# A graph network layer: the plan counted from ramps and one-operand compares in eight pieces, and node halves four groups behind

## The chip, the cores and the metric

The kernel runs on one core of a Trainium2 chip. The metric is the device time of one execution in microseconds, lower is better. One core has TensorE (matmuls and transposes), VectorE, ScalarE, GpSimd and SyncE, which run their own instruction streams and wait for each other on semaphores, and 16 DMA engines that serve the queues of SyncE, ScalarE and GpSimd.

## The reference

`x` has 100000 nodes of 64 numbers. There are 50000 edges, sorted by their receiver `dst`. For every edge, its 64 attributes, its receiver's row and its sender's row go through a two-layer network; the results are summed by receiver; each node's sum and row go through a second network, and the result is added to the row and normalized.

```
edge_in   = concatenate([edges, nodes[receivers], nodes[senders]], axis=-1)   # 50000 x 192
new_edges = relu(edge_in @ We1 + be1) @ We2 + be2                             # hidden width 128
agg       = segment_sum(new_edges, receivers, num_segments=100000)
h2        = relu(concatenate([agg, nodes], axis=-1) @ Wn1 + bn1)
out       = layernorm(nodes + h2 @ Wn2 + bn2)
```

## The kernel before, in words

Edges are worked on in 98 groups of 512 (`EG`), two to a pair `i` (s = 0 and s = 1). Nodes are worked on in 98 halves of 1024 rows (`NPAIRS`). We2 and the aggregate's part of Wn1 are folded into one matrix, so an edge's message has 128 numbers and a record 130 (the receiver's number beside it). Messages are written to HBM (`messages`); a half of nodes reads eight windows of 128 messages each (`load_windows`, L448), one for every 128 nodes, and adds them on TensorE with one-hot matrices (`make_onehots`, L1292; `add_messages`, L815).

For a group of edges, GpSimd gathers rows of `x` by indirect DMAs, 8 to a group at the start (`gather_group`, L589; L597 receivers, L601 senders; in the fast path odd groups need only 4, L606). It waits for the group's ids, which ScalarE lays out (`stage_ids`, L908), and for the turn two groups back, whose buffers it reuses. TensorE then turns the rows (`turn_edges`, L696), ScalarE copies them out of PSUM, TensorE makes the hidden layer (`hide_edges`, L739), ScalarE applies Relu, TensorE makes the messages (`message_edges`, L759), VectorE adds a bias (`make_rec`, L1175) and a DMA stores the records (`store_rec`, L383; by SyncE for the first groups, by ScalarE in the fast path).

Which messages a window holds comes from a **plan**: for every block of 128 nodes, how many edges come before it. VectorE splits every receiver's block number into a high and a low part (`hi16`, `lo16`) and compares them with 0 to 32: `is_hi` is 1 where the high part equals j, `under_lo` is 1 where the low part is under j (`plan_onehot`, L1156, 4 pieces, two tensor-tensor compares each). TensorE multiplies the two for each of 400 columns into one PSUM tile (`plan_count`, L661, 4 pieces of 100 products), and `plan_sum` (L669) turns the counts into starts and sums up flags that say whether the fast path may be taken. SyncE writes the starts to HBM and reads them back into one row (L433, L435), from which it loads the addresses of windows.

The first four groups of edges and the plan form the start. Then every engine chooses the fast path and runs `fast_pairs` (L334) from pair 2. In step t = 2i + s it works on group t and on half h = t - `LAG`, `LAG` = 5: so step (2,0) has edges only, and after the last group (step 97) five halves of nodes are left over. In a step, TensorE's order is written out by hand: turn the group, second layer of the previous half, turn the nodes' rows, hidden layer of the edges, hidden layer of the nodes, add messages, edges' messages, add messages, second layer. A pair's odd step takes its receivers from windows of `x` (`load_receivers`, L464, tile `xwin`, which ScalarE rounds in `halve_receivers`, L1044) and not by gathers. SyncE's queue in a step is: addresses, a wait for stored messages, the next half's windows, ids or receivers of the next pair, the next half's `x`. The fast path is open only where no window needs messages of a group later than `KNOWN_GROUPS` allows for (`limit`).

Of the kernel before, what the change touches and what calls it, by code (L numbers as in the profile page):

```python
# [14 lines left out]
P = 128  # L15
# [8 lines left out]
U = 4  # L24
# [4 lines left out]
def gnn_resnorm(nc, x, src, dst, edges, we1, be1, we2, be2, wn1, bn1, wn2, bn2, out):  # L29
# [23 lines left out]
    LAG = 5  # L53
    KNOWN_GROUPS = LAG - 3
# [4 lines left out]
    PLAN_PARTS = 4  # L59
    assert EROWS * ECOLS == E and N <= PLAN * PLAN * P and NPAIRS == EG and E + P <= EG * GROUP  # L60
# [18 lines left out]
    with ExitStack() as ctx:  # L79
# [23 lines left out]
        count_to = sb("count_to", [EROWS, PLAN + 1], BF16)  # L103
        count_i = sb("count_i", [EROWS, PLAN + 1], I32)
        is_hi = sb("is_hi", [EROWS, ECOLS, PLAN], BF16)
        under_lo = sb("under_lo", [EROWS, ECOLS, PLAN + 1], BF16)
# [90 lines left out]
        ps_under = ps_node[0:PLAN, 0:PLAN + 1]  # L197
# [13 lines left out]
        plan_iota = sem("plan_iota")  # L211
        plan_onehots = sem("plan_onehots")
        plan_counted = sem("plan_counted")
# [118 lines left out]
        LAST = (NPAIRS - 1 + LAG) // 2  # L332
# [68 lines left out]
        def _(sp):  # L401
# [23 lines left out]
            for i, s in ((0, 0), (0, 1), (1, 0)):  # L425
                store_rec(sp, i, s)
# [9 lines left out]
              .then_inc(starts_in, 16)  # L436
            sp.wait_ge(starts_in, 16)
            sp.wait_ge(pad_out, 16)

            def fast():  # L440
# [49 lines left out]
                def step(i):  # L490
                    for s in range(2):
# [5 lines left out]
                        if s == 0 and not (isinstance(i, int) and i > EPAIRS + 1):  # L497
                            sp.wait_ge(rec_out[1], 16 * (i - 1) + 16 * (isinstance(i, int) and i == EPAIRS + 1))
                            sp.sem_inc(sp_passed, 1)
                        elif s == 1 and not (isinstance(i, int) and i > EPAIRS):  # L500
                            sp.wait_ge(rec_out[0], 16 * i)
                            sp.sem_inc(sp_passed, 1)
                        if load_next:
                            load_windows(h + 1, first, s, not half_is(i, s, 0))
# [5 lines left out]
                        if load_next:  # L510
                            load_x(h + 1, s, not half_is(i, s, 0))
# [148 lines left out]
        def _(pe):  # L660
            def plan_count(c):  # L661

                pe.wait_ge(plan_onehots, 2 * c + 2)
                for e in range(c * ECOLS // PLAN_PARTS, (c + 1) * ECOLS // PLAN_PARTS):
                    mm = pe.matmul(ps_under, is_hi[:, e, :], under_lo[:, e, :],  # L665
                                   start=(e == 0), stop=(e == ECOLS - 1))
                mm.then_inc(plan_counted, 1)

            def plan_sum():  # L669
                pe.wait_ge(plan_under, 1)  # L670
# [143 lines left out]
            def fast():  # L814
                def add_messages(i, s, w):  # L815
                    h = 2 * i + s - LAG
                    if w == 0:
                        pe.wait_ge(windows_in[1 - s], 16 * BLOCKS * (i - 2 + s))
                        pe.wait_ge(onehot_made, h + 1)
                    for b in range(U):  # L820
                        mm = pe.matmul(ps_nh2[w][:, :].rearrange("p (u b r) -> p b u r", u=U, b=U)[:, b, :, :],  # L821
                                       windows[:, 1 - s, U * w + b, 0:H],
                                       onehot[:, 1 - s, U * w + b, :].rearrange("p (u r) -> p u r", u=U),
# [3 lines left out]
                def step(i):  # L827
                    for s in range(2):
# [12 lines left out]
                        if nodes_too:  # L841
                            pe.wait_ge(x_in[1 - s], 32 * (i - 2 + s))
                            turn_x(h, 1 - s, first)
# [63 lines left out]
        def _(act):  # L907
# [113 lines left out]
            for e, t in enumerate((dst, src)):  # L1021
                e = 1 - e
                by_pair = t[0:(EG - 2) * GROUP].rearrange("(q s r) -> s q r", s=2, r=GROUP)
                for s in range(2):
# [6 lines left out]
                              t[(EG - 1) * GROUP:E].rearrange("(g r) -> g r", g=1)).then_inc(more_ids_in, 16)  # L1031
            stage_ids(2, 0, 1)
            act.wait_ge(warmed, 1)
# [9 lines left out]
            def fast():  # L1043
# [10 lines left out]
                def step(i):  # L1054
                    for s in range(2):
# [23 lines left out]
                        if has_half(i, s, -2):  # L1079
                            store_half(h - 2, 1 - s)  # L1080
# [45 lines left out]
        def _(dve):  # L1126
# [6 lines left out]
            dve.memset(ones[:, :], 1.0).then_inc(plan_step, 1)  # L1133
            dve.wait_ge(plan_step, 3)
# [17 lines left out]
            dve.tensor_copy(lo16[:, :], blk_lo[:, :]).then_inc(plan_step, 1)  # L1152
            dve.tensor_reduce(faults[0:EROWS, 0:1], in_order[:, :], AX_X, ALU.max).then_inc(faults_made, 1)
            dve.wait_ge(plan_step, 9)
# [32 lines left out]
            plan_onehot(0)  # L1187
# [27 lines left out]
            plan_onehot(1)  # L1215
            plan_onehot(2)
# [10 lines left out]
            dve.wait_ge(plan_under, 1)  # L1227

# [3 lines left out]
            dve.tensor_tensor(over[:, 1, :], ps_starts, limit[:, :], ALU.subtract).then_inc(plan_step, 1)  # L1232
            dve.wait_ge(plan_step, 11)
# [190 lines left out]
```

## Time and profile before

| | us |
|---|---|
| median of 3 runs | 951.24 |
| lowest and highest of them | 949.9 and 951.61 |
| the profiled execution | 951.49 |
| its span in the trace | 949.6 |
| TensorE busy in the span | 889.2 |
| VectorE busy | 791.7 |
| GpSimd busy | 637.7 |
| ScalarE busy | 447.0 |

The trace is of one execution. Its span is what the instructions cover; 1.9 us of the execution's time lie around it. Busy times say how much an engine does, not what ends the kernel; for that the chain of waits and the timeline are read by stage. PEclk is the granted clock of TensorE: 0.50 is 1.2 GHz and 1.00 is 2.4 GHz, and a value between them is a stretch with both.

### The profile page before, as it was taken

The page shows a single profiled execution, that of the slowest core. Times are in us where ns is not written, and L with a number is a line of the kernel's source. Part 1 is how long each engine was busy: PE and PEld are TensorE (multiplying, and loading weights), DVE is VectorE, ACT ScalarE, POOL GpSimd, SP SyncE. Part 2 cuts the span into 40 slices and gives each one's busy share as a digit, 9 for nine tenths or more (in the row PEclk, how much of TensorE's full clock was granted, in tenths as well). Part 3 has the DMA queues.
Part 4 walks back from the last instruction along what each step waited for, and adds up shares of the span by engine and source line. Part 5 has one row for each costly group of instructions (what it writes and reads, how often), then busy time and mean ns, then how long its engine had stood idle before and what let it go on. Part 6 is the DMA issues. An engine that isn't in the chain of part 4 may idle for free.

```text
span 949.6 us, 30795 instructions
## 1 busy us (share of the span) xinstructions
PE 889.2 (94%) x8161; PEld 800.6 (84%) x8161; DVE 791.7 (83%) x2784; ACT 447.0 (47%) x888; POOL 637.7 (67%) x612
## 2 busy tenths in 40 slices
PE   0486999999999999999999999999999999999985
PEld 0365899998998998998998989989989989989984
DVE  7803698898888988888988888889889888889887
ACT  0112455555554545545555545555455455555432
POOL 6876677677677667677677776777776776777300
PEclk9876999999999999999999999999999999999998
DMA  3126799889898898898898888898988988988862
GB/s 76 28 62 160 178 223 229 222 220 239 224 227 229 220 232 222 219 236 223 223 228 224 229 226 227 212 242 220 230 224 221 234 226 219 230 225 222 202 163 85
DMA packets 382846, 194.26 MB, mean 205 GB/s; under 512 B 186314, under 2 KB 360450, under 8 KB 382818
## 3 DMA queue, kind: packets, MB, share of 16 engines
q1 hardware_dynamic: 252439, 110.33, 48.5%
q10 hardware_dynamic: 111306, 64.04, 22.4%
q0 software_dynamic: 19072, 19.57, 10.2%
q8 instruction: 12, 0.20, 0.1%
q14 instruction: 17, 0.13, 0.0%
HBM read 142.00 MB, written 51.80 MB: 204 GB/s over the span
## 4 chain that ended last, share of the span: by engine, by line
PE 90%; DVE 3%; issue 2%; DMA 1%; POOL 1%; ACT 1%; SPq 0%; ACTq 0%; DVEq 0%
PE ps_nh L821 19%; PE ps_new L793 17%; PE ps_nh L785 10%; PE ps_msg L766 10%; PE ps_s L717 7%; PE ps_eh L734 5%; PE ps_node L775 4%; PE ps_eh L754 3%; PE ps_eh L748 3%; PE ps_er L705 3%; PE ps_s L748 2%; PE ps_er L726 2%; PE ps_s L707 1%; PE ps_node L665 1%; PE ps_eh L736 1%
## 5 line engine op out<-in xcount | busy, mean ns | idle before, releaser
L597 POOL DMA_INDIRECT edge_recv<-in_x,gather_ids x204 | 215.0, 1054 | 126.3 <-PE ps_s L707 73.1
L601 POOL DMA_INDIRECT sender<-in_x,gather_ids x204 | 227.9, 1117 | 64.1 <-issue 51.3
L606 POOL DMA_INDIRECT edge_recv<-in_x,gather_ids x188 | 192.8, 1025 | 60.9 <-issue 60.2
L821 PE MATMUL ps_nh<-onehot,windows 128*128 128x128 f32 x1568 | 216.3, 281 | 0.0
L821 PEld LDWEIGHTS ps_nh<-onehot,windows 128*128 128x128 f32 x1568 | 189.9, 191 | 11.9
L793 PE MATMUL ps_new<-wn_sb,nhid 128*128 128x64 f32 x1568 | 196.6, 269 | 0.7
L990 ACT ACTIVATE nhid<-ps_nh,bn_c 128x512 f32<-128x512 f32 x196 | 134.4, 687 | 129.5 <-PE ps_nh L821 128.2
L793 PEld LDWEIGHTS ps_new<-wn_sb,nhid 128*128 128x128 f32 x1568 | 190.2, 192 | 1.7 <-ACT nhid L990 1.6
L1252 DVE TENSOR_TENSOR y<-ps_new,xt 128x512 f32<-128x512 f32 x98 | 67.3, 686 | 63.5 <-PE ps_new L793 63.4
L1303 DVE TENSOR_TENSOR onehot<-place,in_block 128x1024 f32<-128x1024 f32 x98 | 120.0, 1224 | 0.0
L785 PEld LDWEIGHTS ps_nh<-node_t,wn_xx 64*128 64x128 f32 x1568 | 95.4, 188 | 21.9 <-issue 17.2
L785 PE MATMUL ps_nh<-node_t,wn_xx 64*128 64x128 f32 x1568 | 109.2, 279 | 3.4 <-ACT node_t L984 3.4
L1260 DVE BATCH_NORM_STATS2 stats<-y 128x6 f32<-128x64 f32 x784 | 108.9, 212 | 3.3
L766 PE MATMUL ps_msg<-we2n,ehid 128*128 128x128 f32 x784 | 106.8, 280 | 4.7 <-ACT ehid L957 4.7
L766 PEld LDWEIGHTS ps_msg<-we2n,ehid 128*128 128x128 f32 x784 | 97.8, 196 | 6.0 <-ACT ehid L957 6.0
L1178 DVE TENSOR_TENSOR rec<-ps_msg,be2n_b 128x512 f32<-128x512 f32 x98 | 67.0, 684 | 34.1 <-PE ps_msg L766 34.1
L1267 DVE BATCH_NORM_AGGREGATE meanvar<-stats 128x2 f32<-128x6 f32 x784 | 63.0, 153 | 18.6 <-DVE stats L1260 16.2
L984 ACT ACTIVATE node_t<-ps_node 128x512 f32<-128x512 f32 x98 | 58.5, 597 | 38.8 <-PE ps_node L775 24.6
L1287 DVE TENSOR_TENSOR res<-res,rstd 128x512 f32<-128x512 f32 (+1 forms) x99 | 68.0, 687 | 10.2
L717 PE MATMUL ps_s<-pick,xparts 128*128 128x128 f32 x564 | 73.5, 281 | 0.0
L1256 DVE TENSOR_TENSOR y<-y,bn_b 128x512 f32<-128x512 f32 x98 | 67.8, 692 | 3.4
L1005 ACT ACTIVATE std<-meanvar,eps 128x8 f32<-128x8 f32 x98 | 29.6, 302 | 84.5 <-DVE meanvar L1267 69.2
(117 smaller groups left out, 1264.3 us busy)
## 6 DMA issues: line engine op xcount, KB each, us to landing
windows<-messages SPq DMA_DIRECT2D x784, 65.0 KB
xt<-in_x SPq DMA_DIRECT2D x195, 128.0 KB
out<-res ACTq DMA_DIRECT2D x97, 256.0 KB
messages<-rec ACTq DMA_DIRECT2D x94, 260.0 KB
xwin<-in_x SPq DMA_DIRECT2D x188, 96.0 KB
edge_recv<-in_edge_attr ACTq DMA_DIRECT2D x97, 128.0 KB
rel_b<-rels SPq DMA_DIRECT2D x47, 256.0 KB
edge_recv<-in_x,gather_ids POOLq DMA_INDIRECT x392
```

Source lines behind the costliest of these rows:

```text
L597: pool.indirect_dma_start(out=edge_recv[:, s, u, D:2 * D], out_offset=None, in_=x, in_offset=bass.IndirectOffsetOnAxis(ap=gather_ids[:, s, ...
L601: pool.indirect_dma_start(out=sender[:, s, u * D:(u + 1) * D], out_offset=None, in_=x, in_offset=bass.IndirectOffsetOnAxis(ap=gather_ids[: ...
L606: pool.indirect_dma_start(out=edge_recv[:, s, u, D:2 * D], out_offset=None, in_=x, in_offset=bass.IndirectOffsetOnAxis(ap=gather_ids[:, s, ...
L717: pe.matmul(ps_s[:, u * P:(u + 1) * P], xparts[:, u, k, :], pick[:, k, u * P:(u + 1) * P], start=(k == 0), stop=(k == SPAN - 1))
L766: mm = pe.matmul(ps_msg[0:n, u * H:(u + 1) * H], ehid[:, s, u * P:u * P + n], we2n[:, :], start=True, stop=True)
L785: pe.matmul(ps_nh2[w][:, u * P:(u + 1) * P], wn1_xx[w * D:(w + 1) * D, :], node_t[w * D:(w + 1) * D, u * P:(u + 1) * P], start=(u == 0), s ...
L793: mm = pe.matmul(ps_new[:, (w * U + u) * D:(w * U + u + 1) * D], nhid[:, w, u * P:(u + 1) * P], wn2_sb[:, :], start=True, stop=True)
L821: mm = pe.matmul(ps_nh2[w][:, :].rearrange("p (u b r) -> p b u r", u=U, b=U)[:, b, :, :], windows[:, 1 - s, U * w + b, 0:H], onehot[:, 1 - ...
L990: act.activation(nhid[:, w, :], ps_nh2[w][:, :], ACT.Relu, bias=bn1_c[:, 0:1]).then_inc(n_relu, 1)
L1260: st = dve.bn_stats(stats[:, u, :], by_row[:, u, :])
L1287: dve.tensor_tensor(result[:, r, :], result[:, r, :], rstd[:, r].unsqueeze(2).to_broadcast([P, n, D]), ALU.mult)\
L1303: dve.tensor_tensor(onehot[:, slot, :, :], place[:, :].unsqueeze(1).to_broadcast([P, BLOCKS, P]), in_block[:, slot, :].unsqueeze(2).to_bro ...
```

## The change

The plan's two operands are made in another way. `is_hi` is now 25 compares of 400 elements with a constant, one per value of the high part, on VectorE. In place of `under_lo` stands `above_lo`, whose column j is max(j - low part, 0), from 32 Relu operations on ScalarE (scale -1, bias j), ahead of the ids of group 2. The difference of neighbouring columns of the product is the count that `under_lo` gave; VectorE subtracts once after the products. The products come in 8 pieces of 50 and are put between the turn, the hidden layer and the messages of groups 0, 1 and 2; the sum stands after the hidden layer of group 2. The store of group 2 moves on SyncE behind the reading back of the starts, and its bias addition on VectorE behind the plan. `LAG` becomes 4, with the slots and waits that go with it: SyncE's wait ahead of the windows of a half is for messages one group later than before. What is left out below are declarations, new semaphores and slot indices of the same kind.

```
-    LAG = 5
-    KNOWN_GROUPS = LAG - 3
+    LAG = 4
+    KNOWN_GROUPS = LAG - 2
-    PLAN_PARTS = 4
+    PLAN_PARTS = 8
+    HIGHS = (N - 1) // (PLAN * P) + 1
...
-        LAST = (NPAIRS - 1 + LAG) // 2
+        LAST = (NPAIRS + LAG) // 2
...
-            for i, s in ((0, 0), (0, 1), (1, 0)):
-                store_rec(sp, i, s)
+            for s in range(2):
+                store_rec(sp, 0, s)
...
               .then_inc(starts_in, 16)
+            store_rec(sp, 1, 0)
             sp.wait_ge(starts_in, 16)
...
-                        if s == 0 and not (isinstance(i, int) and i > EPAIRS + 1):
-                            sp.wait_ge(rec_out[1], 16 * (i - 1) + 16 * (isinstance(i, int) and i == EPAIRS + 1))
-                            sp.sem_inc(sp_passed, 1)
-                        elif s == 1 and not (isinstance(i, int) and i > EPAIRS):
-                            sp.wait_ge(rec_out[0], 16 * i)
+                        if not (isinstance(i, int) and i > EPAIRS):
+                            sp.wait_ge(rec_out[s], 16 * i + 16 * (s == 1 and isinstance(i, int) and i == EPAIRS))
                             sp.sem_inc(sp_passed, 1)
...
-                pe.wait_ge(plan_onehots, 2 * c + 2)
+                if c == 0:
+                    pe.wait_ge(plan_blank, 2)
+                    pe.wait_ge(plan_onehots, 1)
+                    pe.wait_ge(plan_above, 1)
                 for e in range(c * ECOLS // PLAN_PARTS, (c + 1) * ECOLS // PLAN_PARTS):
-                    mm = pe.matmul(ps_under, is_hi[:, e, :], under_lo[:, e, :],
+                    mm = pe.matmul(ps_above, is_hi[:, e, :], above_lo[:, e, :],
...
-            edge_group(0, 0)
+            turn_edges(0, 0)
             plan_count(0)
-            edge_group(0, 1)
+            hide_edges(0, 0)
             plan_count(1)
+            message_edges(0, 0)
             plan_count(2)
-            edge_group(1, 0)
+            turn_edges(0, 1)
             plan_count(3)
-            turn_edges(1, 1)
+            hide_edges(0, 1)
+            plan_count(4)
+            message_edges(0, 1)
+            plan_count(5)
+            plan_count(6)
+            turn_edges(1, 0)
+            plan_count(7)
+            hide_edges(1, 0)
             plan_sum()
-            hide_edges(1, 1)
-            message_edges(1, 1)
+            message_edges(1, 0)
+            edge_group(1, 1)
...
+            act.wait_ge(warmed, 1)
+            act.wait_ge(plan_step, 4)
+            act.wait_ge(plan_split, 1)
+            for j in range(1, PLAN + 1):
+                rise = act.activation(above_lo[:, :, j], lo16[:, :], ACT.Relu, bias=count_to[:, j:j + 1], scale=-1.0)
+            rise.then_inc(plan_above, 1)
             stage_ids(2, 0, 1)
...
-            def plan_onehot(c):
-
-                n = ECOLS // PLAN_PARTS
-                e = slice(c * n, (c + 1) * n)
-                dve.tensor_tensor(is_hi[:, e, :], hi16[:, e].unsqueeze(2).to_broadcast([EROWS, n, PLAN]),
-                                  count_to[:, 0:PLAN].unsqueeze(1).to_broadcast([EROWS, n, PLAN]), ALU.is_equal)\
-                   .then_inc(plan_onehots, 1)
-                dve.tensor_tensor(under_lo[:, e, :], lo16[:, e].unsqueeze(2).to_broadcast([EROWS, n, PLAN + 1]),
-                                  count_to[:, :].unsqueeze(1).to_broadcast([EROWS, n, PLAN + 1]), ALU.is_lt)\
-                   .then_inc(plan_onehots, 1)
+            for j in range(HIGHS):
+                hot = dve.tensor_scalar(is_hi[:, :, j], hi16[:, :], float(j), None, ALU.is_equal)
+            hot.then_inc(plan_onehots, 1)
...
             make_rec(0, 0)
-            plan_onehot(3)
             make_rec(0, 1)
             note_receivers(1, 0)
-            make_rec(1, 0)
             note_receivers(1, 1)
             dve.wait_ge(plan_counted, PLAN_PARTS)
-            dve.tensor_copy(under[:, :], ps_under).then_inc(plan_under, 1)
+            dve.wait_ge(plan_blank, 2)
+            dve.tensor_copy(under[0:HIGHS, 1:PLAN + 1], ps_above[:, 1:PLAN + 1]).then_inc(plan_under, 1)
             dve.wait_ge(plan_under, 1)
+            dve.tensor_tensor(under[0:HIGHS, 1:PLAN + 1], under[0:HIGHS, 1:PLAN + 1], ps_above[:, 0:PLAN], ALU.subtract)\
+               .then_inc(plan_under, 1)
...
             dve.tensor_scalar(general[:, :], ps_faults, 1.0, None, ALU.min).then_inc(plan_ready, 1)
+            make_rec(1, 0)
             make_rec(1, 1)
...
+                        if half_is(i, s, 0):
+                            make_onehots(0, 0, 0)
```

## Rows read from the trace of the kernel before

**Rows 1.** Busy time by stretch: five engines, then PEclk, DMA share, GB/s.
```profile
100.00:500.00 400.00, 400.00 (x3607) 362.31 (x3607) 350.36 (x1270) 208.41 (x412) 283.51 (x273) 1.00 0.89 224
...
58.00:60.00 2.00, 2.00 (x82) 2.00 (x79) 0.00 (x0) 0.12 (x1) 1.70 (x2) 0.77 0.54 164
...
96.00:98.00 2.00, 2.00 (x21) 1.37 (x20) 0.00 (x0) 0.69 (x1) 1.39 (x3) 0.88 0.52 117
```

**Rows 2.** The chain of waits, first 130 us: start, us, piece.
```profile
24.36 0.02 ACT gather_ids L912
...
26.54 1.11 PE ps_er L705 x4
...
38.25 9.69 issue
...
73.34 1.45 DMA starts_row<-starts
...
78.26 3.29 DMA xwin<-in_x
...
101.57 0.45 PE ps_er L705 x4
...
109.63 0.45 PE ps_s L717 x4
...
127.11 1.34 PE ps_s L717 x12
```

**Rows 3.** The timeline of the start, VectorE and GpSimd: start, us, instruction.
```profile
7.59 3.48 DVE L1160 TENSOR_TENSOR is_hi<-hi,count_to 125x3200 bf16<-125x3200 bf16 x1
...
8.50 3.38 POOL L601 DMA_INDIRECT sender<-in_x,gather_ids  x1 [0.30 <-issue]
```

**Rows 4.** The timeline: ScalarE's last early DMA issue, and Relus of two widths.
```profile
10.53 0.43 ACTq L1030 DMA_DIRECT2D id_rows<-in_src  x1
...
32.31 0.47 ACT L957 ACTIVATE ehid<-ps_eh,be_c 128x256 f32<-128x256 f32 x1 [3.33 <-PE ps_s L754]
...
32.69 0.47 ACT L957 ACTIVATE ehid<-ps_s,be_c 128x256 f32<-128x256 f32 x1
...
912.03 1.33 ACT L990 ACTIVATE nhid<-ps_nh,bn_c 128x512 f32<-128x512 f32 x2
```

**Rows 5.** The timeline: TensorE's counts and messages at the start.
```profile
35.21 3.04 PE L665 MATMUL ps_node<-under_lo,is_hi 125*32 125x33 bf16 x100
...
54.59 2.08 PE L766 MATMUL ps_msg<-we2n,ehid 128*128 128x128 f32 x8 [0.94 <-ACT ehid L957]
...
66.89 1.16 PE L766 MATMUL ps_msg<-we2n,ehid 128*128 128x128 f32 x8 [0.94 <-ACT ehid L957]
...
67.98 2.68 PE L665 MATMUL ps_node<-under_lo,is_hi 125*32 125x33 bf16 x100
```

**Rows 6.** The timeline: entry into the fast path.
```profile
75.34 0.94 POOL L601 DMA_INDIRECT sender<-in_x,gather_ids  x1 [0.30 <-issue]
...
80.17 1.09 PE L705 MATMUL ps_er<-ident,edge_recv 128*128 128x128 f32 x4 [3.35 <-DMA sender<-in_x,gather_ids]
...
83.90 1.29 SPq L362 DMA_DIRECT2D xt<-in_x  x2
```

**Rows 7.** The timeline: store, loads and ScalarE's use, in the middle.
```profile
121.40 0.40 ACTq L394 DMA_DIRECT2D messages<-rec  x1
...
124.91 4.16 SPq L455 DMA_DIRECT2D windows<-messages  x8
...
129.87 1.89 SPq L474 DMA_DIRECT2D xwin<-in_x  x4
...
136.64 0.85 ACT L1049 ACTIVATE xparts<-xwin 128x768 fp32r<-128x768 f32 x1
```

**Rows 8.** The timeline: TensorE's node turns in the tail.
```profile
908.19 0.61 PE L775 MATMUL ps_node<-ident,xt 128*128 128x128 f32 x4
...
914.58 0.61 PE L775 MATMUL ps_node<-ident,xt 128*128 128x128 f32 x4
```

More of the change, by code:

```diff
@@ L58, in gnn_resnorm @@
     ECOLS = E // EROWS
-    PLAN_PARTS = 4
-    assert EROWS * ECOLS == E and N <= PLAN * PLAN * P and NPAIRS == EG and E + P <= EG * GROUP
+    PLAN_PARTS = 8
+    HIGHS = (N - 1) // (PLAN * P) + 1
+    assert HIGHS <= PLAN and ECOLS % PLAN_PARTS == 0 and EROWS * ECOLS == E and N <= PLAN * PLAN * P and NPAIRS == EG and E + P <= EG * GROUP
     starts = nc.dram_tensor("starts", [PLAN, PLAN], I32, kind="Internal").ap()
@@ L102, in gnn_resnorm @@
         lo16 = sb("lo16", [EROWS, ECOLS], BF16)
-        count_to = sb("count_to", [EROWS, PLAN + 1], BF16)
+        count_to = sb("count_to", [EROWS, PLAN + 1])
         count_i = sb("count_i", [EROWS, PLAN + 1], I32)
-        is_hi = sb("is_hi", [EROWS, ECOLS, PLAN], BF16)
-        under_lo = sb("under_lo", [EROWS, ECOLS, PLAN + 1], BF16)
+        is_hi = sb("is_hi", [EROWS, ECOLS, HIGHS], BF16)
+        above_lo = sb("above_lo", [EROWS, ECOLS, PLAN + 1], BF16)
         under = sb("under", [PLAN, PLAN + 1])
@@ L211, in gnn_resnorm @@
         plan_iota = sem("plan_iota")
+        plan_split = sem("plan_split")
+        plan_blank = sem("plan_blank")
         plan_onehots = sem("plan_onehots")
+        plan_above = sem("plan_above")
         plan_counted = sem("plan_counted")
@@ L495, in step @@
                             first = first_edges(h + 1)
-                        if s == 0 and not (isinstance(i, int) and i > EPAIRS + 1):
-                            sp.wait_ge(rec_out[1], 16 * (i - 1) + 16 * (isinstance(i, int) and i == EPAIRS + 1))
-                            sp.sem_inc(sp_passed, 1)
-                        elif s == 1 and not (isinstance(i, int) and i > EPAIRS):
-                            sp.wait_ge(rec_out[0], 16 * i)
+                        if not (isinstance(i, int) and i > EPAIRS):
+                            sp.wait_ge(rec_out[s], 16 * i + 16 * (s == 1 and isinstance(i, int) and i == EPAIRS))
                             sp.sem_inc(sp_passed, 1)
                         if load_next:
-                            load_windows(h + 1, first, s, not half_is(i, s, 0))
+                            load_windows(h + 1, first, 1 - s, not half_is(i, s, 0))
                         if has_edges(i + 1):
@@ L510, in step @@
                         if load_next:
-                            load_x(h + 1, s, not half_is(i, s, 0))
+                            load_x(h + 1, 1 - s, not half_is(i, s, 0))
                 fast_pairs(sp, step, ahead=1)
@@ L821, in add_messages @@
                         mm = pe.matmul(ps_nh2[w][:, :].rearrange("p (u b r) -> p b u r", u=U, b=U)[:, b, :, :],
-                                       windows[:, 1 - s, U * w + b, 0:H],
-                                       onehot[:, 1 - s, U * w + b, :].rearrange("p (u r) -> p u r", u=U),
+                                       windows[:, s, U * w + b, 0:H],
+                                       onehot[:, s, U * w + b, :].rearrange("p (u r) -> p u r", u=U),
                                        start=False, stop=(b == U - 1))
@@ L841, in step @@
                         if nodes_too:
-                            pe.wait_ge(x_in[1 - s], 32 * (i - 2 + s))
-                            turn_x(h, 1 - s, first)
+                            pe.wait_ge(x_in[s], 32 * (i - 1))
+                            turn_x(h, s, first)
                         if edges_too and s == 0:
@@ L1133, in _ @@
             dve.memset(ones[:, :], 1.0).then_inc(plan_step, 1)
+            dve.memset(under[:, :], 0.0).then_inc(plan_blank, 1)
+            dve.memset(above_lo[:, :, 0], 0.0).then_inc(plan_blank, 1)
             dve.wait_ge(plan_step, 3)
@@ L1232, in _ @@
             dve.tensor_tensor(over[:, 1, :], ps_starts, limit[:, :], ALU.subtract).then_inc(plan_step, 1)
+            dve.wait_ge(plan_step, 10)
+            dve.tensor_reduce(worst[:, :], over[:, :, :], AX_X, ALU.max).then_inc(plan_step, 1)
             dve.wait_ge(plan_step, 11)
-            dve.tensor_reduce(worst[:, :], over[:, :, :], AX_X, ALU.max).then_inc(plan_step, 1)
-            dve.wait_ge(plan_step, 12)
             dve.tensor_scalar(worst_over[:, 0:1], worst[:, 0:1], float(BLOCK_EDGES), None, ALU.is_gt)\
@@ L1339, in step @@
                         if has_half(i, s, -1):
[L1340 removed]
+                            norm_nodes(h - 1, 1 - s, i - 3 + s)
                         if has_half(i, s, 1):
[L1342 removed]
+                            make_onehots(h + 1, 1 - s, i - 2 + s)
                         if has_edges(i):
```

23 lines of the change are left out of this document (9 added, 14 removed).

## The prediction

> **What bounds the kernel now.** I read four views, in this order. The table by stage [rows 1] comes first: from 100 to 500 us TensorE is busy all of the 400 us, at the upper clock level (2.4 GHz). So the long middle is TensorE's own stream, and nothing that runs beside it matters there unless it makes TensorE wait. The chain of waits [rows 2] then shows the start. The first turn of edge group 0 begins at 26.54; after group 0 and 100 of the count's products TensorE stands still for 9.69 us, up to 47.94; the plan's result is back in SBUF at 73.34 + 1.45 = 74.79; and only at 101.57 does the pair i = 3 begin, from where a pair takes 127.11 - 109.63 = 17.48 us. Its first half takes 109.63 - 101.57 = 8.06, its second therefore 9.42. The start is made of waits, and it is there that time can be had.
>
> The timeline of the start [rows 3] gives the reason for the 9.69 us. The gathers of groups 0 to 4 are 40 indirect DMAs, issued one by one by GpSimd. One takes 0.94 us with 0.30 before it [rows 6], but 3.38 when it meets one of VectorE's compares, which last 3.48: the gather issued at 8.50 ends at 11.88, 0.8 us after the compare (7.59 + 3.48 = 11.07). Eight of these compares and their like run before 43 us (four of L1160 and four of L1163, alike; the first stands in [rows 3]), and they hold back gathers of groups 0 and 1. TensorE's turn of group 1 waits for them. The timeline of the end [rows 8] shows the tail: a half of nodes without edges beside it takes 914.58 - 908.19 = 6.39 us.
>
> **The change, part by part.**
>
> *The compares.* Eight tensor-tensor compares of 3200 or 3300 elements leave VectorE, some 28 us of work. 25 compares of 400 elements against a constant come in. Each new one is bounded from above by 400/3200 of 3.48 plus a start-up that small operations show elsewhere, so under 0.5 us, and 25 of them under 12.5 us; they start at 7.6 and end between 15 (at 0.3 each) and 20. Nobody needs them before 31 (below), so they cost nothing on the path; that cover would have to shrink by 11 us. A gather that meets one waits at most for that one. Eight such waits of up to 0.5 add 4 us at most; I take 1.5.
>
> *The ramps.* ScalarE gets 32 operations 125x400. They stand behind its DMA issues, whose last begins at 10.53 and takes 0.43, so they start at 10.96 [rows 4]. The nearest rows are Relu with a bias column, 256 wide: 0.47 us, the next starting 0.38 after it; and 512 wide: two in 1.33, which with the same overlap of 0.09 is 0.71 each and a spacing of 0.62 [rows 4]. Straight between these, 400 wide, lies 0.51. 32 x 0.51 = 16.3, end at 27.3. Bounds: 0.38 gives 23.1, 0.62 gives 30.8. The Trainium skill, "ScalarE: Activation LUTs", section "What ACT_TABLE_LOAD costs", gives 280 ns + 0.833 ns an element with a bias column and an overlap of 93 ns, by which 32 of them would be 16.6 us, an estimate that puts the end 0.3 later. Its rules for kernel authors put relu on VectorE, which speaks against this placing; here the row that decides is who waits behind it on ScalarE.
>
> Queued behind the ramps on ScalarE are the ids of group 2, which ran at 24.36 [rows 2], and then the copies that prepare the weights, after which TensorE turns group 0, 26.54 - 24.36 = 2.18 later. So the first turn moves from 26.54 to 27.3 + 2.2 = 29.5. That is a loss of 3 us, and everything after it counts from there. GpSimd's group 2 needs that turn (it reuses the buffer): six turns take some 1.55 (four 1.11 [rows 2]), so it can start at 31.0. Groups 0 and 1 are out by then: from 8.50 [rows 3], the second of them, 15 x 1.24 + 1.5 makes 28.6.
>
> *The counts.* The same 400 products, in 8 pieces of 50, now lie in the pauses in which TensorE waited for ScalarE's copies and Relus. 100 of them take 3.04 at the lower level of the clock (1.2 GHz) and 2.68 at the upper [rows 5], so a piece 1.5 or 1.34. A group's messages take 2.08 at the lower and 1.16 at the upper [rows 5]. From 47.94 to 54.59 + 2.08 = 56.67 a whole group takes 8.7 at the lower level, of which some 1.9 are pauses for the copies (0.94 and the like) and Relus; 6.8 is work: turn 1.55, messages 2.08, the rest, 3.2, the hidden layer. At the upper level I halve these: 0.8, 1.1, 1.6 and a short pause, 3.7 in all. The granted clock rose at about 59 (0.77 in 58 to 60 [rows 1]), 4.4 us after the last pause before 54.59; and at about 96 (0.88 in 96 to 98 [rows 1]), some 9 us after the last pause there. I take 8 us here: turn and hidden layer of group 0 at the lower level (4.8) with two pieces (3.0), then messages (1.1), group 1 (3.7), the turn of group 2 (0.8) and six pieces (8.0). Sum 21.4, near 21.5; end of the counts 29.5 + 21.5 = 51.0, against 67.98 + 2.68 = 70.66 [rows 5]. Wholly at the lower level it is 6.8 x 2 + 1.5 + 8 x 1.5 = 27, so 56.5. Group 1's rows (last gather at 27.4) and group 2's (from 31.0, last at 39.7) land before their turns near 40 and 49 even with the longest landing of [rows 6], 4.8.
>
> *The plan's way to SyncE.* Counts to plan in SBUF took 74.79 - 70.66 = 4.13. The subtraction adds 0.2 and the hidden layer of (1,0), which now stands before the sum, adds 1.6 to 1.8 where a turn of 0.8 stood: 5.2, so 56.2. The store of group 2 is now SyncE's last wait before the fast path, behind a message step that follows the sum: about 0.4 more, 56.6. From there the spacing of before holds: x of half 0 at 83.90 - 74.79 = +9.11 [rows 6], behind the windows, so x is issued at 65.7 to 67.0. It lands at most 3.29 after its last issue (the receivers' rows at 78.26 [rows 2]): 69.6. GpSimd's group 4 is issued by 31.0 + 23 x 1.24 = 59.5 and lands by 64.4 if it takes the 4.83 from 75.34 to 80.17 [rows 6]. So x, not the gathers, is late next, with 5 us between them.
>
> *LAG 4.* The first half of nodes moves into step (2,0), which held edges alone, and the last lone half leaves the tail: 6.4 us. In (2,0) TensorE stops after its first turn until x has landed (69.6). The rest is a first half of a pair without that turn (0.45 for four of six [rows 2], so 0.7), 8.06 - 0.7 = 7.4 at the upper level; TensorE has idled, so 8 of its us run at the lower level as above, and it takes 11.4. Then (2,1) at 9.42: pair 3 begins at 69.6 + 11.4 + 9.4 = 90.4 instead of 101.57, 11.2 earlier.
>
> *The tighter wait.* A half's windows need the messages of one group further on. Before, that store was issued a whole step earlier. Now, in every second step, it is the one at 121.40, and SyncE wants the windows at 124.91 [rows 7], 3.5 us later. A store of 256 KB under load is not seen landing. Bounds: the 1.45 of the plan's small read [rows 2] and the 4.83 of the gathers [rows 6]; a DMA of like size, 3.29, is nearest, so 0 to 1.3 us of delay for SyncE, likely none. Behind the windows in its queue stand the receivers' rows of the next pair, issued 129.87 to 131.76; by 3.29 they land at 134.7, and ScalarE takes them at 136.64 [rows 7]. That cover is 1.9 us. I cost it at nothing, up to a store of 5.4 us. The Trainium skill, "DMA: Bandwidth & Descriptors", section "Anatomy of one DMA", says that the semaphore waits for the receipt of the last byte, and that this can take surprisingly long towards HBM; that speaks against this part, and its fit of 2.0 us + bytes / 436e3 would make a lone store 2.6 us, an estimate that no run here shows under load.
>
> *Sum.* 11.2 + 6.4 = 17.6. The profiled execution took 951.49 (span 949.6 and 1.9 around it), so 933.9; the median 951.24 stands 0.25 below it: 933.6, put at 934.
>
> **Rivals.** (a) *The store binds the middle.* Place: SyncE's wait before the windows. If the store needs more than 5.4 us, the loop store, windows, receivers' rows, next pair no longer fits in 17.48, and every us beyond costs one in each of 46 pairs. From 5.4 + 17.6/46 = 5.8 us on the kernel is slower than before; at 6.4 it takes 934 + 46 = 980. For it: the DMA engines are 0.89 busy there [rows 1]. Against: none of the landings seen is over 4.83. (b) *The clock stays low.* Counts end at 56.5 rather than 51.0: 939.5. For it: the 9 us at 96. Against: the rise near 59 came in the counts themselves. (c) *GpSimd doesn't get in between compares.* If the gathers are held until the last compare as they were until the end of a long one, so that the spreading does not do what it says, groups 0 and 1 end at 34 to 39 and not 28.6. Group 2 starts 3 to 8 us late, group 4 lands at 67.4 to 72.4, and its turn of 1.55 ends 0.6 before to 4.4 after x lands at 69.6: 934 to 938. The Trainium skill, "SBUF — State Buffer", section "SBUF: two separate sides", says that the pair of ports is held for a whole instruction, also by a one-operand operation in a two-port mode. (d) *Shorter ramps.* At 0.38 they end 4.2 earlier. GpSimd's groups then start at 28.6 rather than 31.0, and group 4 lands at 62.0, turned before x lands at 65.4: 930.
>
> **How the numbers follow.** Forecast 0.60; (a) 0.11, of which 0.08 slower, 0.02 no change and 0.01 still faster; (b) 0.14; (c) 0.05; (d) 0.10. The range goes from 927 ((d) with an earlier rise of the clock) to 943 ((b) with the longer ramps), and leaves out (a). Two tenths of a per cent, 1.9 us, is what a measurement of this kernel can tell from no change: faster 0.90, same 0.02, slower 0.08.
>
> **What would show it.** Right: gathers near 1.0 us before 30 us, the first turn at 29 to 30, end of the counts near 51, no stop of 9.69 us before group 1, x turned for the first time near 70, pair 3 near 90, pairs of 17.48, four lone halves in the tail. Wrong: pairs longer than 17.5 with TensorE waiting for ScalarE's receivers' rows or for windows (a); messages of group 1 still at 2.08 (b); gathers of 3 us in 8 to 20 (c).

## The result, and the profile after

The changed kernel takes 976.84 us (median of 4, 975.61 to 980.35) against 951.42 before: ratio 1.0279, 95% interval 1.0255 to 1.0302. It is slower by 25 us where 17 us of gain were forecast. The profiled execution took 976.04, its span is 974.2.

First the chain of waits of the changed kernel (start, us, piece), as [rows 2] showed it of before:

```profile
10.40 56.37 ACT above_lo L1049 x32
68.69 1.11 PE ps_er L710 x4
...
87.44 1.35 PE ps_node L670 x50
91.02 2.67 DMA starts<-starts_sb
93.71 1.38 DMA starts_row<-starts
104.92 2.88 DMA xt<-in_x
107.84 1.12 PE ps_node L780 x4
```

The first long piece is new: ScalarE's 32 ramps, 56.37 us instead of 16.3. Everything behind them has about the forecast length: 1.9 us to the first turn (2.2 forecast), 20.1 to the end of the counts (21.5), 6.3 to the plan in SBUF (5.2), 12.7 to x (13.4).

The timeline of the start shows the other two engines (start, us, instruction, in brackets the idle time before it), beside [rows 3]:

```profile
7.12 22.97 DVE L1177 TENSOR_SCALAR is_hi<-hi 125x400 bf16<-125x400 bf16 x25
...
6.64 24.08 POOL L599 DMA_INDIRECT edge_recv<-in_x,gather_ids  x1 [4.01 <-ACT gather_ids L925]
31.03 0.94 POOL L603 DMA_INDIRECT sender<-in_x,gather_ids  x1 [0.30 <-issue]
```

The 25 compares take 22.97 us, 0.92 each, where under 0.5 was allowed, and GpSimd's first gather is held through all of them: 24.08 us, where one that nothing holds takes 0.94. That the ramps hide this here is tested below.

The middle, by stretches (the columns of [rows 1]; first the length and TensorE's busy time):

```profile
140.00:500.00 360.00, 357.48 (x3220) 324.24 (x3217) 314.70 (x1140) 186.02 (x369) 260.50 (x244) 1.00 0.92 224
500.00:880.00 380.00, 379.16 (x3416) 343.67 (x3416) 332.77 (x1211) 196.67 (x389) 276.29 (x261) 1.00 0.92 225
```

TensorE is idle 2.5 and 0.8 us; in the kernel before it is busy all of both stretches ([rows 1] shows it up to 500). A finer mark is TensorE's pick of receivers, once in each pair (timeline; pairs 3 and 48, before and after):

```profile
109.44 1.53 PE L717 MATMUL ps_s<-pick,xparts 128*128 128x128 f32 x12
...
897.75 1.53 PE L717 MATMUL ps_s<-pick,xparts 128*128 128x128 f32 x12
```

```profile
134.55 1.54 PE L722 MATMUL ps_s<-pick,xparts 128*128 128x128 f32 x12
...
927.40 1.54 PE L722 MATMUL ps_s<-pick,xparts 128*128 128x128 f32 x12
```

Read at these marks, a span falls into three parts. Of before they are 109.44, 897.75 - 109.44 = 788.31, and 949.6 - 897.75 = 51.85. The changed kernel:

| part | before | after | difference |
|---|---|---|---|
| start, up to the pick of pair 3 | 109.44 | 134.55 | +25.1 |
| middle, to the pick of pair 48 | 788.31 | 792.85 | +4.5 |
| tail, to the end of the span | 51.85 | 46.80 | -5.1 |
| span | 949.6 | 974.2 | +24.6 |

So the start is the matter, and the middle gives back most of what the tail gained.

### The profile page after: what moved, and what is told of

Same layout as the page of the kernel before. It is cut to its first block, busy times and chain, and to the rows that moved or that the text cites. A ratio compares the mean times of both kernels' runs of the same rounds, so it can differ in the third digit from the quotient of the medians.

```text
span 974.2 us, 30757 instructions
## 1 busy us (share of the span) xinstructions
PE 882.6 (91%) x8161; PEld 797.8 (82%) x8161; DVE 786.4 (81%) x2804; ACT 502.8 (52%) x920; POOL 654.6 (67%) x612
## 4 chain that ended last, share of the span: by engine, by line
PE 69%; SPq 10%; DMA 9%; ACT 6%; issue 4%; DVE 1%; ACTq 1%; DVEq 0%
PE ps_nh L834 15%; PE ps_new L798 13%; PE ps_nh L790 8%; PE ps_msg L771 7%; ACT above_lo L1049 6%; SPq L460 6%; DMA xt<-in_x 5%; PE ps_s L722 5%; PE ps_node L780 4%; PE ps_eh L739 4%; DMA messages<-rec 3%; PE ps_eh L759 2%; PE ps_eh L753 2%; PE ps_er L710 2%; SPq L366 2%
## 5 line engine op out<-in xcount | busy, mean ns | idle before, releaser
L599 POOL DMA_INDIRECT edge_recv<-in_x,gather_ids x204 | 233.8, 1146 | 137.9 <-PE ps_s L712 84.2
L603 POOL DMA_INDIRECT sender<-in_x,gather_ids x204 | 219.5, 1076 | 64.1 <-issue 54.4
L608 POOL DMA_INDIRECT edge_recv<-in_x,gather_ids x188 | 199.4, 1060 | 62.5 <-issue 59.2
L790 PEld LDWEIGHTS ps_nh<-node_t,wn_xx 64*128 64x128 f32 x1568 | 97.1, 191 | 20.8 <-issue 17.1
L771 PE MATMUL ps_msg<-we2n,ehid 128*128 128x128 f32 x784 | 104.0, 276 | 0.9 <-ACT ehid L970 0.9
L771 PEld LDWEIGHTS ps_msg<-we2n,ehid 128*128 128x128 f32 x784 | 95.4, 192 | 1.2 <-ACT ehid L970 1.1
```

Source lines behind the costliest of these rows:

```text
L599: pool.indirect_dma_start(out=edge_recv[:, s, u, D:2 * D], out_offset=None, in_=x, in_offset=bass.IndirectOffsetOnAxis(ap=gather_ids[:, s, ...
L603: pool.indirect_dma_start(out=sender[:, s, u * D:(u + 1) * D], out_offset=None, in_=x, in_offset=bass.IndirectOffsetOnAxis(ap=gather_ids[: ...
L608: pool.indirect_dma_start(out=edge_recv[:, s, u, D:2 * D], out_offset=None, in_=x, in_offset=bass.IndirectOffsetOnAxis(ap=gather_ids[:, s, ...
L771: mm = pe.matmul(ps_msg[0:n, u * H:(u + 1) * H], ehid[:, s, u * P:u * P + n], we2n[:, :], start=True, stop=True)
L790: pe.matmul(ps_nh2[w][:, u * P:(u + 1) * P], wn1_xx[w * D:(w + 1) * D, :], node_t[w * D:(w + 1) * D, u * P:(u + 1) * P], start=(u == 0), s ...
```

## The experiments

**What a lone bf16 costs.** In the changed kernel both operands have the value j as their innermost index, so column j is written as single bf16: 66 bytes apart on ScalarE, 50 bytes apart on VectorE. This kernel is the one before, with operations of 125x400 from the same bf16 source put behind its end, four of each form; its own time therefore says nothing. For example:

```
flat16 = under_lo[:, :, :].rearrange("p e j -> p (e j)")
act.activation(flat16[:, 400 * k:400 * k + 400], lo16[:, :], ACT.Relu, ...)   # contiguous
act.activation(flat16[:, k:k + 1597:4], lo16[:, :], ACT.Relu, ...)            # one bf16 each 8 bytes
act.activation(cube[:, :, k], lo16[:, :], ACT.Relu, ...)                      # one bf16 each 66 bytes
act.activation(pairs2[:, :, k, :], ..., ACT.Relu, ...)                        # two bf16 each 132 bytes
```

> The kernel before, with work added behind its end: four Relus on ScalarE and four one-operand compares on VectorE of 125x400 into each of ten kinds of destination, and 32 products on TensorE with operands at three steps. Theory A (the step decides: 2-byte results written 50 to 66 bytes apart are slow, whatever the operation): on ScalarE 0.5 us from start to start into neighbouring elements and about 1.76 at 66 bytes, also slow for 4-byte results 20 bytes apart; on VectorE 0.2 against 0.92. Theory B (2-byte results that don't fill a 4-byte word are slow): slow from a step of 4 bytes on, and 4-byte results 20 bytes apart fast. Theory C (this Relu with scale and bias column from a 2-byte source is slow by itself): 1.76 everywhere. For TensorE: 27 to 30 ns a product at any step if its reads don't mind, several times that if they do.

Groups of instructions of this kernel (busy us of four, mean ns of one). ScalarE: 66 bytes, 16 bytes, 8 bytes, pairs, contiguous, f32 at 20 bytes. VectorE: 64 bytes, 8 bytes, pairs, contiguous, f32 at 20 bytes:

```profile
L1165 ACT ACTIVATE under_lo<-lo,eps 125x400 bf16<-125x400 bf16 x4 | 7.2, 2164 | 0.0
L1157 ACT ACTIVATE under_lo<-lo,eps 125x400 bf16<-125x400 bf16 x4 | 7.6, 2263 | 0.0
L1153 ACT ACTIVATE under_lo<-lo,eps 125x400 bf16<-125x400 bf16 x4 | 3.9, 1153 | 0.0
L1173 ACT ACTIVATE under_lo<-lo,eps 125x400 bf16<-125x400 bf16 x4 | 2.2, 636 | 0.0
L1145 ACT ACTIVATE under_lo<-lo,eps 125x400 bf16<-125x400 bf16 x4 | 2.2, 616 | 6.1 <-PE ps_node L916 6.1
L1181 ACT ACTIVATE zeros<-lo,eps 125x400 f32<-125x400 bf16 x4 | 3.3, 970 | 0.0
...
L1489 DVE TENSOR_SCALAR is_hi<-hi 125x400 bf16<-125x400 bf16 x4 | 3.8, 1248 | 0.0
L1477 DVE TENSOR_SCALAR is_hi<-hi 125x400 bf16<-125x400 bf16 x4 | 1.9, 642 | 0.0
L1497 DVE TENSOR_SCALAR is_hi<-hi 125x400 bf16<-125x400 bf16 x4 | 1.0, 392 | 0.0
L1469 DVE TENSOR_SCALAR is_hi<-hi 125x400 bf16<-125x400 bf16 x4 | 0.8, 260 | 4.6 <-PE ps_node L916 4.6
L1505 DVE TENSOR_SCALAR zeros<-hi 125x400 f32<-125x400 bf16 x4 | 1.6, 528 | 0.0
```

Operations on one engine overlap, so the spacing of two is (busy - mean) / 3, to a few hundredths of a us. On ScalarE that is 0.53 contiguous, 0.92 at 8 bytes, 1.78 at 16 and 1.68 at 66; with two bf16 side by side, 132 bytes apart, it is 0.52 again. On VectorE it is 0.18, 0.42 at 8 bytes, 0.85 at 64, and 0.20 in pairs. A lone f32 at 20 bytes costs ScalarE 0.78 and VectorE 0.36. Contiguous f32 takes 0.53 and 0.28, so a step alone adds up to half. What costs 3.2 and 4.7 times as much as contiguous bf16 is a 2-byte result alone in its word with the next one 16 bytes or more away; two bf16 that fill a word, 132 bytes from the next two, cost next to nothing extra. Theory B comes nearest, but not where it has the price begin: at a step of 4 bytes a lone bf16 takes only 0.59 and 0.28. 32 x 1.68 = 53.8, and the ramps took 56.4: that is 95% of their price.

The Trainium skill, "ScalarE: Activation LUTs", section "What ACT_TABLE_LOAD costs", gives 280 ns + 0.833 ns an element; 400 of them would be an estimate of 613 ns, and the contiguous row has 616. The row at 66 bytes, 2164, is not in its formula, which says nothing of where the result goes.

The same run has products on TensorE with both operands at a step of 16 bytes (L914) and of 800 (L916), at the lower level of the clock (0.50), and 22 contiguous ones (L912) ahead of them:

```profile
946.01 0.81 PE L912 MATMUL ps_node<-under_lo,is_hi 125*32 125x33 bf16 x22 [2.74 <-issue]
946.66 2.17 PE L914 MATMUL ps_node<-under_lo,is_hi 125*32 125x33 bf16 x32
948.65 2.20 PE L916 MATMUL ps_node<-under_lo,is_hi 125*32 125x33 bf16 x32
```

That is 68 and 69 ns each; the contiguous ones start 30 ns apart (946.01 to 946.66). So a step in what TensorE reads has its price too.

**The lag alone.** The kernel before with `LAG` 4 and what goes with it, the plan untouched:

```
-    LAG = 5
-    KNOWN_GROUPS = LAG - 3
+    LAG = 4
+    KNOWN_GROUPS = LAG - 2
...
-                            load_x(h + 1, s, not half_is(i, s, 0))
+                            load_x(h + 1, 1 - s, not half_is(i, s, 0))
```

> LAG 4 alone, the plan as before. From the trace of after: the middle loses 4.7 us (45 pairs in 792.9 instead of 788.1), the tail wins 5.2, and step (2,0) has to wait for x, which before landed unseen under the edges of that step: x issued at 83.9 to 85.2, turned at 88.1, pair 3 from 18.8 later, 106.9 against 101.57, a loss of 5.3. So about 956, slower than before by 5. If LAG 4 is the gain it looked like in the forecast: 943 to 946.

955.98 us, ratio 1.0057 (1.0038 to 1.0077). Start 114.44, middle 794.51, tail 45.25. The tail gives 6.6, as forecast. The middle takes back 6.2, and the start 5.0. The start's loss is TensorE's wait for x in the first step (timeline); the second row is from the waits of 135 to 880 us (us in total, times, longest):

```profile
88.60 1.12 PE L772 MATMUL ps_node<-ident,xt 128*128 128x128 f32 x4 [9.80 <-DMA xt<-in_x]
```

```profile
PEld ps_eh L745 <- ACT edge_recv_t L936: 7.1, 40, 0.4
```

In the middle of this kernel no matmul waits for x. Nearly every pair is some 0.13 us longer than before (17.62 to 17.68 against 17.51 or 17.52), and TensorE's weight load waits 40 times for ScalarE's copy of the turned rows, which it doesn't in the kernel before. That is another loss than the one of the changed kernel's middle, which is traced below; why ScalarE is later here stays open.

**The plan alone.** The changed kernel with `LAG` back at 5.

> The new plan and order of the start alone, LAG 5. If all that is lost lies in the ramps: the first turn of the fast path at 103 to 104 as in after, pair 3 21.4 later at 125, so 23.5 over before: 975. If LAG 4 had its part in the loss: 965 or less.

973.24 us, ratio 1.0228 (1.019 to 1.0266). Start 132.59, middle 788.32, tail 50.79. So 22 of the 25 us are lost without `LAG` 4, all of them in the start; the intervals of this run and of the changed kernel overlap. The middle is that of before to 0.01 us.

**Contiguous operands.** The changed kernel with the value outermost, so that the writes are contiguous and the products read single bf16 800 bytes apart:

```
-        above_lo = sb("above_lo", [EROWS, ECOLS, PLAN + 1], BF16)
+        above_lo = sb("above_lo", [EROWS, PLAN + 1, ECOLS], BF16)
...
-                    mm = pe.matmul(ps_above, is_hi[:, e, :], above_lo[:, e, :],
+                    mm = pe.matmul(ps_above, is_hi[:, :, e], above_lo[:, :, e],
```

> After with the two operands laid out with the edge column innermost, so that Relus and compares write neighbouring elements and TensorE reads at a step of 800 bytes; all else as in after. Theory A or B, and reads that cost TensorE nothing: ramps in 16 us, first turn near 29, counts end near 51, and with the middle and the tail as measured in after about 938. If TensorE pays for the step: 400 products in more than 11 us, the rest added (at 100 ns each 29 us more). Theory C: ramps of 56 us again, 975. Gathers meet compares of 0.2 us: if they are held from the first compare to the last again, that is 5 us and not 23.

954.29 us, ratio 1.0055 (1.003 to 1.0081). Timeline of the start, the stretch from 50 to 70, and those of two of the eight pieces:

```profile
11.12 16.71 ACT L1049 ACTIVATE above_lo<-lo,count_to 125x400 bf16<-125x400 bf16 x32 [4.89 <-issue]
...
29.89 1.11 PE L710 MATMUL ps_er<-ident,edge_recv 128*128 128x128 f32 x4 [0.54 <-ACT we2n L1056]
31.36 3.35 PE L670 MATMUL ps_node<-above_lo,is_hi 125*25 125x33 bf16 x50
...
50.00:70.00 20.00, 20.00 (x244) 18.07 (x242) 0.94 (x3) 1.81 (x5) 8.39 (x9) 0.59 0.15 36
...
54.30:57.40 3.10, 3.10 (x50) 3.10 (x50) 0.00 (x0) 0.94 (x3) 2.19 (x4) 0.93 0.29 64
66.90:70.10 3.20, 3.20 (x51) 3.12 (x50) 0.00 (x0) 0.87 (x2) 1.89 (x2) 0.50 0.05 10
```

The ramps now take 16.71 us and the first turn comes at 29.89, both within half a us of the forecast (16.3; 29.5). But 50 products take 3.35 us, 67 ns each, and about as much in all eight pieces, where the changed kernel needs 1.43. The granted clock is mostly at its lower level, 1.2 GHz (0.59 here; 1.00 in the same part of the changed kernel), but that isn't the cause: the piece from 54.3 at 0.93 and the one from 66.9 at 0.50 take the same 3.35. The counts end at 70.2 instead of 51. The price had moved from the writers to the reader.

**Pairs.** Two neighbouring edge columns lie side by side, the value one level further out:

```
-        above_lo = sb("above_lo", [EROWS, ECOLS, PLAN + 1], BF16)
+        above_lo = sb("above_lo", [EROWS, ECOLS // 2, PLAN + 1, 2], BF16)
...
-                    mm = pe.matmul(ps_above, is_hi[:, e, :], above_lo[:, e, :],
+                    mm = pe.matmul(ps_above, is_hi[:, e // 2, :, e % 2], above_lo[:, e // 2, :, e % 2],
...
-                rise = act.activation(above_lo[:, :, j], lo16[:, :], ...
+                rise = act.activation(above_lo[:, :, j, :], lo16[:, :].rearrange("p (c r) -> p c r", r=2), ...
```

> The changed kernel, with both operands of the counting products laid out as [edge column / 2][value][2], so that the ramps and the compares write two bf16 side by side (one whole 4-byte word) and the products read single bf16 at a step of 4 bytes. Theory (the loss of the change is the price of lone 2-byte results): the 32 ramps take 32 x 0.53 = 17 us instead of 56.4, the 25 compares about 5 instead of 23, the first gather is no longer held; first turn of the edges at about 30.4 us, counts end at about 52, pair (3,0) at about 91.5, and with the 847.5 us that after shows from there to the end, 940.9 us in all. Rival (any step in what TensorE reads costs what 800 B cost in e4_contig, 67 ns a product): counts end near 70, pair (3,0) near 106, 954 us. Rival (the ramps were not what delayed the start): 975 us.

934.56 us, ratio 0.9836 (0.9816 to 0.9856). The chain of this kernel:

```profile
11.16 17.00 ACT above_lo L1049 x32
...
49.35 1.36 PE ps_node L670 x50
52.94 2.56 DMA starts<-starts_sb
55.52 1.60 DMA starts_row<-starts
66.89 2.73 DMA xt<-in_x
```

42 us of the changed kernel's time were the layout of two tensors. The products, at a step of 4 bytes, cost no more than the contiguous ones of before (1.36 for 50, against 2.68 for 100 [rows 5]). The expectation of 940.9 was 6 too high: it took over the changed kernel's first steps and tail, and here pair 3 came 4.5 earlier than that and the tail was 2.4 shorter.

**One operand at a time.** First only the ramps in pairs, the compares as in the change; then the reverse.

> Only the ramps' result in pairs, the compares' result still single bf16 at a step of 50 bytes. The ramps fall to 17 us as in e5; the compares keep 23 us. If they hold GpSimd's first gather until they end (24 us in the changed kernel, where the ramps covered it), the first group lands near 42 us instead of 27 to 30, the first turn comes at about 42, counts end near 63, pair (3,0) near 103 and the time is about 952 us. If the hold costs nothing, it equals e5_pairs (about 941).

951.19 us, ratio 1.0014 (0.9998 to 1.003): the expected 952. Its timeline:

```profile
7.25 23.12 DVE L1177 TENSOR_SCALAR is_hi<-hi 125x400 bf16<-125x400 bf16 x25
...
6.84 23.92 POOL L599 DMA_INDIRECT edge_recv<-in_x,gather_ids  x1 [4.21 <-ACT gather_ids L925]
```

With the ramps short, the held gather is late next. The first turn comes at 43.13, and the start is 109.13: no better than before.

> The fourth corner beside the changed kernel, e7_ramps_paired and e5_pairs: the compares' result in pairs, the ramps' result still single bf16 at a step of 66 bytes. The compares fall from 23 to about 5 us and the first gathers are free by 13 us, but ScalarE is in its ramps until about 67, with the weights' copies behind them: first turn at 68 to 69 us as in the changed kernel, 976 us. If the held gathers had a share in the 25 us that the start lost, it is that much faster.

971.95 us (2 runs), ratio 1.0226 (1.0207 to 1.0245). The first turn comes at 68.73 and the start is 134.74, against 68.69 and 134.55 in the changed kernel, so the held gathers had no share in its start. The expected 976 is missed by 4 all the same: this run's middle is 791.25 and its tail 44.31, 1.6 and 2.5 shorter, with the same code in both. The four corners of the start are then 134.55 (change), 134.74 (compares in pairs), 109.13 (ramps in pairs) and 95.01 (both). The layout of the ramps is worth 25.4; that of the compares 14.1 once the ramps are short, and nothing before.

**The lag, with the start repaired.** Pairs, and `LAG` at 5.

> The same paired operands on the kernel whose node halves stay five groups behind (e3_plan_only). By e3 (973.2) less the 35 us of the shorter ramps: 938 us, that is 2 to 4 us under e5_pairs, since the halves four groups behind cost about 4 us net (e2_lag_only: 956.0 against 951.2). If the lag of four only pays once x is no longer what the first step waits for, e5_pairs is the faster of the two by up to 5 us.

933.93 us, ratio 0.9814 (0.9787 to 0.9842), the same as e5_pairs within the intervals and not the forecast 2 to 4 less. By parts: start 93.06 against 95.01, middle 788.32 against 792.83, tail 50.62 against 44.36. `LAG` 4 gains 6.3 and loses 6.5.

**Where the middle loses, and a version that doesn't.** In the chain of the changed kernel, one of the seven places in the middle where it runs over x (start, us, piece):

```profile
446.21 4.22 DMA messages<-rec
...
450.94 0.34 SPq L460
...
460.68 0.35 SPq L460
...
465.65 0.58 SPq L366
466.43 6.98 DMA xt<-in_x
473.46 0.66 PE ps_node L780 x4
```

The store lands 4.22 after its issue. SyncE, which waited for it, issues two lots of windows, receivers' rows and two lots of x without another wait, until 466.2. The last x lands 6.98 us after its issue, and by the timeline TensorE has then waited 1.28 for it. The store stands on ScalarE behind the copy of the turned x. Two edits to e5_pairs try to shorten this chain: the store ahead of that copy, and, in the first step alone, TensorE's edge work ahead of its turn of x.

```
-                        if nodes_too:
-                            copy_nodes(h, first)
...
                         if s == 0 and has_edges(i - 1):
                             store_rec(act, i - 1, 1)
+                        if nodes_too:
+                            copy_nodes(h, first)
...
+                        if first:
+                            pe.wait_ge(x_in[s], 32 * (i - 1))
+                            turn_x(h, s, first)
```

> e5_pairs with two orders changed. In the first step of the loop TensorE does the turn, the products and the messages of edge group 4 before it turns x, instead of waiting for x ahead of them; and ScalarE issues the store of the previous group's messages before it copies the turned x, in every step. Theory (what is left of the lag of four is a wait for x in the first step and a store that lands 0.5 to 1.6 us too late in the loop): pair (3,0) 3 to 6 us earlier than in e5_pairs, the middle up to 4 us shorter, so 931 to 938 us. Rival (x lands late anyway and the work behind it is as long): as e5_pairs within 2 us.

932.89 us, ratio 0.9817 (0.98 to 0.9834). Start 96.36, middle 788.28, tail 44.26: the middle is that of before, the start 1.4 longer than in e5_pairs. The first of the two edits alone:

> e5_pairs with the one edit in ScalarE's queue alone: in every step the store of the previous group's messages is issued before the copy of the turned x. The first step of TensorE is as in e5. In e8_reordered the middle was 4.6 us shorter than in e5, and the first step 1.4 us longer (pair (3,0) at 88.3 instead of 87.0). Theory (the store alone gave the middle, the other order of the first step lost): SyncE's wait for the store falls from 17.3 us in 24 times to under 5, TensorE busy 400 of 400 us from 100 to 500, and span 932.2 - 4.6 = 927.6, time 929.5. Rival (the new order of the first step moved the loop out of the store's way): as e5_pairs, 934.

930.85 us, ratio 0.9795 (0.9782 to 0.9808), the lowest median here; its interval lies under that of e5_pairs and overlaps those of e6_pairs_lag5 and e8_reordered. SyncE's waits for the store (us in total, times, longest), of e5_pairs and of this kernel:

```profile
SPq L504 <- DMA messages<-rec: 17.3, 24, 1.4
```

```profile
SPq L504 <- DMA messages<-rec: 2.7, 3, 1.4
```

Middle 788.58, tail 44.30: the store's place alone gives the 4.3 us. In both traces with the early store the middle is within 0.3 of before; in the five with the new plan, `LAG` 4 and the store in its old place it is 1.3 to 5.5 longer. Around 458 it goes out 0.5 us after TensorE begins to turn x (458.29 to 457.80), against 1.04 after in the changed kernel (463.73 to 462.69). The start is 96.32, though, as in e8_reordered: the longer start goes with the store's new place and not, as the expectation had it, with the order of TensorE's first step, which changed nothing that can be measured.

## Why the prediction was wrong, step by step

| step | forecast | after | pairs (e5) |
|---|---|---|---|
| ramps, us | 16.3 | 56.4 | 17.0 |
| first turn | 29.5 | 68.7 | 30.2 |
| end of the counts | 51.0 | 88.8 | 50.7 |
| plan in SBUF | 56.2 | 95.1 | 57.1 |
| x landed | 69.6 | 107.8 | 69.6 |
| pair 3 begins | 90.4 | 126.5 | 87.0 |
| middle against before | 0 | +4.5 | +4.5 |
| tail against before | -6.4 | -5.1 | -7.5 |
| span | 932.0 | 974.2 | 932.2 |

**The ramps** are the step that failed: "Straight between these, 400 wide, lies 0.51. 32 x 0.51 = 16.3", with bounds of 23.1 and 30.8 for their end. The rows it rests on [rows 4] write f32, 256 and 512 wide, and both bounds come from those rows. The new operation writes single bf16 66 bytes apart, a form no row of before has, and it took 1.76 from one to the next. The count of elements was right, their layout was never priced. That one term is 40.1 us too small; with the layout repaired it is 17.0. For contiguous results the 0.51 was right (16.71 for 32 in e4_contig), and rival (d)'s 0.38 out of reach. The forecast gave a slower kernel a chance of 0.08, all of it on rival (a); the cause that came had none.

**The compares** failed in the same way: "under 0.5 us" rests on a compare with contiguous results [rows 3], and they took 0.92. The bound was called an upper one and was none. "A gather that meets one waits at most for that one" failed too: it waited for all 25. Rival (c), that GpSimd doesn't get in between compares, came true, far beyond its 8 us of lateness: one gather of 24.08. It cost nothing in the changed kernel, behind ramps of 56.4 us, and costs all of the gain of the start once these are short (e7_ramps_paired).

**What followed the ramps held.** From first turn to end of counts, 21.5 forecast, 20.1 measured; x issued 9.1 to 9.2 us behind the plan's landing, in the changed kernel and in e5_pairs; group 4 ahead of x by 5 us in the forecast, and by 5.1 in e5_pairs (turn at 64.59, x at 69.67). Rival (b), the low clock, did not come: the pieces took 1.43 from the second on, near the upper level's price of 1.34, and the messages of group 1 took 1.16 and not 2.08. Steps (2,0) and (2,1) were forecast at 20.8 from x's landing; they took 18.7 in the changed kernel and 17.4 in e5_pairs, so "8 of its us run at the lower level" was too much: behind x's turn at 107.84 in the changed kernel the granted clock is 0.50 up to 112, 0.60 from 112 to 114 and 1.00 from there.

**LAG 4.** The tail is about right: 6.4 us of gain forecast, and against the same kernel with `LAG` 5 it is 6.6 in e2, 6.3 in e5 and 4.0 in the changed kernel. "I cost it at nothing, up to a store of 5.4 us" was wrong, although the store landed in 4.1 to 4.4 us. The cover had been measured at the receivers' rows alone. x, which stands behind them and behind a second lot of windows on the same queue, was not followed in the loop, and "none of the landings seen is over 4.83": x took up to 6.98. So 4.5 us went in the middle. The fit for a lone store that the prediction takes from the Trainium skill, "DMA: Bandwidth & Descriptors", section "Anatomy of one DMA", is given there for DMAs of GpSimd's queue; these stores are ScalarE's. Rival (a) is right in its place and wrong in its price: no pair lost a fixed amount beyond a threshold; in the changed kernel TensorE waits for x 9 times, 7.5 us in all, of which 3.5 in the first step; the other 4.0 are most of the middle's 4.5 (us in total, times, longest):

```profile
PE ps_node L780 <- DMA xt<-in_x: 7.5, 9, 3.5
```

**That 934 came out in e5_pairs** is in part luck: the middle's 4.5 is set off by steps (2,0) and (2,1), 3.4, and the tail, 1.1 better.

Open: why x lands in 6 to 7 us in those stretches and in 2.9 at the start; why the same loop loses 1.3 us in e4_contig, 2.9 in e10_compares_paired and 5.5 in e7_ramps_paired; and why the start is 1.3 longer with the earlier store.

## What to carry to other kernels

Price a small operation by a row whose result has the same element size and the same step, not only the same number of elements; where no row has it, the bound above must be wide, and the first thing to measure is that form. If a column has to be written into an interleaved operand, keep two bf16 of it side by side: here the writers then paid next to nothing (0.52 against 0.53 us, 0.20 against 0.18), and the reader, at a step of 4 bytes, nothing (27 ns a product). When a wait is moved on a DMA queue, follow every transfer behind it to its consumer, not the nearest one only.

## What the runs showed of the hardware that was not expected

- A bf16 result alone in its word, 16 bytes or more from the next, takes ScalarE 1.7 to 1.8 us and VectorE 0.85 for 400 elements (e1_probe), against 0.53 and 0.18 contiguous. Two side by side 132 bytes apart take 0.52 and 0.20. The Trainium skill, "SBUF — State Buffer", section "Door 1: The DMA port swizzle", asks for two accesses in each line of 16 bytes and gives 8 bf16 as the stride that is free. The pairs agree with the first; but one bf16 each 8 bytes, two in a line, already takes 0.92 and 0.42, and a stride of 8 takes ScalarE 1.78.
- TensorE's products from operands 800 bytes apart take 67 ns at either level of the clock (e4_contig), and 68 at a step of 16 bytes at the lower one (e1_probe), where contiguous ones take 27 [rows 5] and 30 (e1_probe); at a step of 4 bytes they take 27 (e5_pairs).
- A row of slow one-operand compares on VectorE held a gather of GpSimd for 24.08 us, from the first to the last, in pairs for 5.42; 25 contiguous ones, together no shorter than those in pairs (5.13 us), let gathers through at 0.94 to 1.25 (e4_contig).
